# Turning the gathered rows of a routed FFN on VectorE instead of TensorE

**Profiler page.** One profiled execution on the slowest core, in us unless ns is written; L12 is line 12 of the kernel. 1 busy time (PEld: TensorE's weight loads), 2 busy tenths in 40 slices (PEclk: granted clock), 3 DMA queues, 4 the chain that ended last, 5 costly groups with the idle time before them and its releaser, 6 DMA issues. The chain is left out here.

```text
span 2742.8 us, 50937 instructions
## 1 busy us (share of the span) xinstructions
PE 2429.5 (89%) x9260; PEld 1405.8 (51%) x9261; DVE 1798.1 (66%) x7091; ACT 1256.3 (46%) x4239; POOL 997.4 (36%) x1367
## 2 busy tenths in 40 slices
PE   4997999929997997999929994998799999999995
PEld 2554555515554664555515553886355555555552
DVE  4886999959997977999959997767122222222221
ACT  1005999928885206999928885620000000000000
POOL 0104666527774104666537773210111111111110
PEclk9999999959998999999959997999899999999997
DMA  4006888819885006888748884212732462334223
GB/s 155 22 24 202 264 265 265 263 56 307 303 308 192 28 25 214 267 265 264 245 155 303 301 305 142 63 47 106 243 91 46 131 218 46 71 103 128 46 49 76
DMA packets 137625, 452.84 MB, mean 165 GB/s; under 512 B 20849, under 2 KB 44818, under 8 KB 137470
## 3 DMA queue, kind: packets, MB, share of 16 engines
q0 software_dynamic: 69664, 328.90, 38.2%
q1 hardware_dynamic: 67890, 123.14, 13.8%
HBM read 417.66 MB, written 38.30 MB: 166 GB/s over the span
## 5 line engine op out<-in xcount | busy, mean ns | idle before, releaser
L1047 PE MATMUL lg_ps<-hd_parts,lg_ohT 128*128 x2208 | 438.5, 329 | 48.9 <-ACT lg_ohT L1095 27.2
L949 POOL DMA_INDIRECT lg_hse<-hs_table,src_columns x368 | 352.9, 959 | 328.3 <-POOLq L806 123.2
L1147 DVE CUSTOM_DVE_ANT_0 lg_tt<-lg_tt,lg_arow 128x96 f32<-128x96 f32 x2208 | 408.0, 245 | 0.0
L1047 PEld LDWEIGHTS lg_ps<-hd_parts,lg_ohT 128*128 128x128 bf16 x2208 | 208.6, 97 | 307.9 <-issue 190.5
L2621 ACT ACTIVATE h<-h 128x512 f32<-128x512 f32 x46 | 28.9, 629 | 707.0 <-DVE h L2656 707.0
L1051 PE MATMUL lg_ps<-lg_hse,ident 128*128 128x388 f32 x736 | 300.6, 490 | 0.0
L2542 PE MATMUL routed_psG<-expert_weights,h 128*128 x552 | 250.9, 605 | 12.2 <-issue 12.2
L1312 PE MATMUL ag_ps<-expert_weights 128*128 128x388 f32 x736 | 242.1, 492 | 12.9 <-ACT expert_weights L1327 12.7
L1312 PE MATMUL ag_ps<-ag_msg,ag_oh 128*128 128x388 f32 x736 | 242.5, 493 | 11.7 <-DVE ag_msg L1354 11.7
L2577 PE MATMUL routed_psY<-expert_weights,h 128*128 x736 | 246.8, 489 | 2.5 <-DVE h L2670 2.5
L2542 PE MATMUL routed_psU<-expert_weights,h 128*128 x552 | 244.5, 592 | 0.0
(11 more groups left out here) (415 smaller groups left out, 3939.9 us busy)
## 6 DMA issues: line engine op xcount, KB each, us to landing
lg_dstrow<-sorted_dst SPq DMA_DIRECT2D x184, 128.0 KB, 4.9
expert_weights<-in_L_ffn_Wu_dram SPq DMA_DIRECT2D x9, 1536.0 KB, 10.9
expert_weights<-in_L_ffn_Wg_dram SPq DMA_DIRECT2D x9, 1536.0 KB, 14.4
expert_weights<-in_L_ffn_Wd_dram SPq DMA_DIRECT2D x9, 1536.0 KB, 17.2
lg_hse<-hs_table,src_columns POOLq DMA_INDIRECT x368, 5.2
xn_table<-expert_weights SPq DMA_DIRECT2D x11, 384.0 KB, 4.1
hs_table<-proj_row SPq DMA_DIRECT2D x10, 388.0 KB, 2.3
hs_table<-mid_row SPq DMA_DIRECT2D x10, 388.0 KB, 2.4
```

What stands on the lines that cost most here:

```text
L949: self.pool.indirect_dma_start(self.hse[:, k, j, :], None, self.K.hs_tab, bass.IndirectOffsetOnAxis(ap=self.K.srccol[:, 2 * n + j:2 * n + ...
L1047: last = pe.matmul(ps[q][j][:, a, 0:HW], ohT[:, k % ONEHOT_SLOTS, j * P:(j + 1) * P], K.hdp[:, bass.ds(b, 1), part_, a * HW:(a + 1) * HW], ...
L1147: last = dve.tensor_tensor_reduce(out=t4[:, x // HH, cols], in0=t4[:, x // HH, cols], in1=arow[:, x // HH % 2, cols], scale=1.0, scalar=0. ...
```

**Timings so far.**

| | before |
|---|---|
| time, median of 3 runs | 2744.27 us |
| the profiled execution's own time | 2744.51 us |
| its span in the profile | 2742.8 us |
| TensorE (PE) busy, whole span | 2429.5 us (89%) |
| VectorE (DVE) busy | 1798.1 us (66%) |
| ScalarE (ACT) busy | 1256.3 us (46%) |
| GpSimd (POOL) busy | 997.4 us (36%) |
| 1925 to 2720 us, the routed stage: PE busy | 771.42 of 795.00 us |
| the same stretch: DVE, ACT, POOL busy | 176.48, 63.96, 134.91 us |
| the same stretch: granted TensorE clock, DMA share | 0.98 of full speed, 0.37 |

**Task.**

```python
DIM, HID, E, TOPK_E = 768, 512, 16, 4
# xt: (1250, 768); w_full: (1250, 16), zero but for the 4 experts chosen for a token
up  = silu(einsum('td,edh->teh', xt, Wu) + bu)
gt  = einsum('td,edh->teh', xt, Wg) + bg
act = up * gt * w_full[:, :, None]
y   = einsum('teh,ehd->td', act, Wd) + w_full @ bd
sh  = silu(xt @ sWu + sbu) * (xt @ sWg + sbg)      # the shared expert
y   = y + sh @ sWd + sbd
```

**Patch.** The table is gathered in quarter rows of 192 numbers. Partition group a (32 partitions) of the gathered tile holds, in column block j, quarter a of the row of token 32j + t. A DVE transposition of 32 x 32 blocks, one instruction a tile, then leaves quarter a of all 128 rows on partition group a, with the tokens along the free axis. The gate and up weights are loaded so that the partitions hold the matching rows, in four transfers of 32 partitions each for each matrix. The head computes the indices of the quarters with four small matmuls more and a few DVE steps.

```diff
+Q = 4
+QW = DM // Q
-LOADS = 6 * 16
+LOADS = (2 * Q + 4) * 16
...
# the head, GpSimd: rows of tiles 0 and 1
         for k in range(2):
-            pool.indirect_dma_start(K.xe[:, k, :], None, K.xn_tab,
-                                    bass.IndirectOffsetOnAxis(ap=K.pairs[:, k, 0:1], axis=0)).then_inc(K.rows_in[k], 16)
+            for j in range(Q):
+                pool.indirect_dma_start(K.xe[:, k, j * QW:(j + 1) * QW], None,
+                                        K.xn_tab.rearrange("n (q w) -> (n q) w", q=Q),
+                                        bass.IndirectOffsetOnAxis(ap=K.quarter[:, k, j:j + 1], axis=0))\
+                    .then_inc(K.rows_in[k], 16)
...
# the head, TensorE, behind its last product
+        def spread_tokens():
+            pe.wait_ge(self.tokens_made, 1)
+            for j in range(Q):
+                last = pe.matmul(self.psX[:, 0, j * TM:(j + 1) * TM],
+                                 self.members[:, j, :, :].rearrange("p q t -> p (q t)"), self.tokens[:, :],
+                                 start=True, stop=True)
+            last.then_inc(self.tokens_spread, 1)
...
# the head, DVE, while it makes the tables
+        step(dve.tensor_copy(self.which_i[:, :], K.iota_part[:, 0:1]))
+        step(dve.tensor_scalar(self.which_i[:, :], self.which_i[:, :], (P // Q).bit_length() - 1, None,
+                               ALU.arith_shift_right))
+        step(dve.tensor_copy(self.which[:, :], self.which_i[:, :]))
+        step(dve.tensor_copy(self.members[:, :, :, :],
+                             K.ident[:, :].rearrange("p (j a t) -> p j a t", j=Q, a=1).broadcast_to([P, Q, Q, P // Q])))
...
# the head, DVE, at its end
-        step(dve.tensor_scalar(K.pairs[:, :, 0], self.psP[:, 0:TM], K.iota_part[:, 0:1], float(NP), ALU.add, ALU.add))
+        dve.tensor_scalar(self.tokens[:, :], self.psP[:, 0:TM], K.iota_part[:, 0:1], float(NP), ALU.add, ALU.add)\
+           .then_inc(self.tokens_made, 1)
+        dve.wait_ge(self.tokens_made, 1)
+        step(dve.tensor_copy(K.pairs[:, :, 0], self.tokens[:, :]))
         step(dve.tensor_copy(K.pairs[:, :, 1].bitcast(F32), self.psP[:, TM:2 * TM]))
+        dve.wait_ge(self.tokens_spread, 1)
+        step(dve.tensor_scalar(K.quarter[:, :, :], self.psX[:, 0, 0:Q * TM].rearrange("p (j n) -> p n j", j=Q), float(Q),
+                               self.which[:, 0:1], ALU.mult, ALU.add))
         dve.engine_nop().then_inc(self.pairs_made, 1)
...
# load_expert, SyncE
-    for dram, at, n, w in MATRICES:
+    for dram, at, n, w in MATRICES[0:2]:
+        quarters = A["L0_ffn_" + dram][bass.ds(e, 1)].rearrange("e (q k p) n -> q p (e k) n", q=Q, k=n)
+        for q in range(Q):
+            rows = slice(q * P // Q, (q + 1) * P // Q)
+            sp.dma_start(K.W[rows, bass.ds(slot, 1), at:at + n * w].rearrange("p s (k n) -> p (s k) n", n=w),
+                         quarters[q]).then_inc(K.weights_in, 16)
+    for dram, at, n, w in MATRICES[2:]:
...
# routed stage, GpSimd
-                    pool.wait_ge(x_turned, n - 1 + C)
+                    pool.wait_ge(xT_made, n - 1 + C)
...
-                    pool.indirect_dma_start(xe[:, k, :], None, K.xn_tab,
-                                            bass.IndirectOffsetOnAxis(ap=ix[k][:, :], axis=0)).then_inc(x_in[k], 16)
+                    for j in range(Q):
+                        pool.indirect_dma_start(xe[:, k, j * QW:(j + 1) * QW], None,
+                                                K.xn_tab.rearrange("n (q w) -> (n q) w", q=Q),
+                                                bass.IndirectOffsetOnAxis(ap=ix[k][:, j:j + 1], axis=0))\
+                            .then_inc(x_in[k], 16)
...
# routed stage, TensorE
             def first():
-                turn_x(0, 0, 0)
                 up(0, 0, gate(0, 0, 0))
-                turn_x(1, 1, 0)
             def step(n, k, it):
                 s = gate(n, k, it)
                 turn_act(n - 1, 1 - k)
                 up(n, k, s)
-                pe.wait_ge(actT_made, n)
-                pe.nop(nofuse=True)
-                turn_x(n + 1, 1 - k, it + (1 if k else 0))
                 down(n - 1, 1 - k)
...
# routed stage, ScalarE: take_x, the two copies out of PSUM, is gone
# routed stage, DVE
+            def take_x(n, k, it):
+                dve.wait_ge(x_in[k], 16 * Q * it + 16 * Q)
+                dve.nop(nofuse=True)
+                dve.transpose(xT[:, k, :, :].rearrange("p c (j t) -> p j c t", j=Q),
+                              xe[:, k, :].rearrange("p (j c f) -> p j c f", j=Q, c=KC)).then_inc(xT_made, 1)
...
             def first():
+                take_x(0, 0, 0)
+                take_x(1, 1, 0)
                 add_biases(0, 0)
                 multiply(0, 0)
             def step(n, k, it):
                 take_act(n - 1, 1 - k)
+                take_x(n + 1, 1 - k, it + (1 if k else 0))
                 add_biases(n, k)
                 multiply(n, k)
                 add_y(n - 1, 1 - k, it if k else it - 1)
```

More of the change, by code:

```diff
@@ L1729 @@
 NEWTON = ((0.703952253, 0.703952253 * 2.38924456), (0.5, 1.5))
+SHARED_LOADS = 6 * 16
 class Head:
@@ L1799, in __init__ @@
         self.place, self.lane = (sb(n, [P, TOPE, NT], I32) for n in ("place", "lane"))
+        self.tokens_made, self.tokens_spread = sem("tokens_made"), sem("tokens_spread")
+        quarters = Arena(K.quarters)
+        self.members = quarters.take([P, Q, Q, P // Q])
+        self.tokens = quarters.take([P, TM])
+        self.which = sb("which", [P, 1])
+        self.which_i = sb("which_i", [P, 1], I32)
         self.psX = ctx.enter_context(nc.psum_tensor("head_psX", [P, 2, 512], F32))
@@ L1936, in gate @@
             if i == 0:
-                pe.wait_ge(K.shared_in, LOADS)
+                pe.wait_ge(K.shared_in, SHARED_LOADS)
             if i >= 2:
@@ L1999, in pe @@
             sum_pairs_beside(p)
+        spread_tokens()
     def act(self, act):
@@ L2057, in silu @@
             if i == 0:
-                act.wait_ge(K.shared_in, LOADS)
+                act.wait_ge(K.shared_in, SHARED_LOADS)
             else:
@@ L2143, in multiply @@
             if i == 0:
-                dve.wait_ge(K.shared_in, LOADS)
+                dve.wait_ge(K.shared_in, SHARED_LOADS)
             if i >= 2:
@@ L2431, in routed_experts @@
         y_out = [sem(f"y_out{k}") for k in range(2)]
-        x_turned, xT_made, up_made, silu_made, act_made, act_turned, actT_made, y_made, y_taken = (
-            sem("x_turned"), sem("xT_made"), sem("up_made"), sem("silu_made"), sem("act_made"), sem("act_turned"),
+        xT_made, up_made, silu_made, act_made, act_turned, actT_made, y_made, y_taken = (
+            sem("xT_made"), sem("up_made"), sem("silu_made"), sem("act_made"), sem("act_turned"),
             sem("actT_made"), sem("y_made"), sem("y_taken"))
         index_set, place_set, y_free = sem("index_set"), sem("place_set"), sem("y_free")
-        ix = [sb(f"ix{k}", [P, 1], I32) for k in range(2)]
+        ix = [sb(f"ix{k}", [P, Q], I32) for k in range(2)]
         iy = [sb(f"iy{k}", [P, 1], I32) for k in range(2)]
@@ L2470, in gather_pair @@
                     n = 2 * i + k
-                    pool.wait_ge(x_turned, n - 1 + C)
+                    pool.wait_ge(xT_made, n - 1 + C)
                     pool.nop(nofuse=True)
-                    pool.tensor_copy(ix[k][:, :], K.pairs[:, bass.ds(n, 1), 0]).then_inc(index_set, 1)
+                    pool.tensor_copy(ix[k][:, :], K.quarter[:, bass.ds(n, 1), :].rearrange("p n j -> p (n j)"))\
+                        .then_inc(index_set, 1)
                     pool.wait_ge(index_set, n - 1)
                     pool.nop(nofuse=True)
-                    pool.indirect_dma_start(xe[:, k, :], None, K.xn_tab,
-                                            bass.IndirectOffsetOnAxis(ap=ix[k][:, :], axis=0)).then_inc(x_in[k], 16)
+                    for j in range(Q):
[3 more added lines that the diff above has]
+                            .then_inc(x_in[k], 16)
                     if when > 1 or (when, k) == (1, 1):
@@ L2527, in _ @@
         def _(pe):
-            def turn_x(n, k, it):
-                pe.wait_ge(x_in[k], 16 * it + 16)
-                pe.nop(nofuse=True)
[L2532 to L2535, removed]
             def slot_of(n):
@@ L2546, in gate @@
             def gate(n, k, it):
-                pe.wait_ge(xT_made, n + 1)
+                pe.wait_ge(xT_made, n + 1 + C)
+                pe.nop(nofuse=True)
                 pe.wait_ge(act_made, n - 1 + C)
@@ L2609, in _ @@
             act.sem_inc(y_taken, 1)
[L2611 to L2616, removed]
             def silu(n, k):
@@ L2623, in first @@
             def first():
-                take_x(0, 0)
                 silu(0, 0)
-                take_x(1, 1)
             def step(n, k, it):
                 silu(n, k)
-                take_x(n + 1, 1 - k)
             def last(turn):
@@ L2637, in _ @@
         def _(dve):
-            dve.sem_inc(x_turned, C)
+            dve.sem_inc(xT_made, C)
```

(3 more changed lines are left out.)

**Forecast.** The prediction took TensorE to bound the routed stage. Its terms, -36.6 given back, +8 gathers, +2 index steps and +5 load, summed to -21.6 us, about 2723 us; it predicted 2724 us, range 2710 to 2746 us.

**After the run.** The kernel now needs 0.63% less time.

The changed kernel takes 2727.55 us, the median of four runs (2726.33 to 2731.47 us), against 2744.96 us for the kernel before in four runs. The ratio is 0.9937, its 95% interval 0.9924 to 0.9949: 17.4 us faster.

A forecast was written before the change was run, and what follows sets the result against it.

The forecast's parts named there:

- TensorE sets the time, and DVE and GpSimd have room for the new work.: Routed stage: TensorE runs gapless; a tile adds one DVE pass, about 1.0 us, and 3 x 1.33 us on GpSimd.
- 36.6 us given back for the transpositions of 44 tiles: Routed stage, tiles 2 to 45: taking six transpositions of x off TensorE saves 0.83 us a tile, 36.6 us.
- Eight gathers in place of two, ahead of the barrier where the routed stage begins, cost 8 us: End of the head: eight gathers, with two 1.33 us apart before, delay the routed stage by about 8 us.
- 2 us for the index steps: Start: the spreading matmuls and the added DVE steps cost about 2 us.
- 5 us for the load of expert 1's weights, with six more transfers onto 32 partitions each: Start of the routed stage: six more transfers to issue, onto 32 partitions each, may stretch the 20 us load by 5.
- The way to the other side: Half-rate gate and up loads, 13 us more at the start and three later runs: +25 us, 2770 us; chance slower 0.10.

**Why the prediction was right, and which terms were off.**

The main cause of the measured outcome, 17.4 us faster: TensorE bounded the routed stage without a gap, and the change took 0.66 us of transpositions off each of 44 tiles there, 29.0 us; a longer start of the stage took 14.7 us back. Putting six transpositions a tile back on TensorE, alone, made the changed kernel 30.1 us slower (2757.69 us).

- **TensorE sets the time, and DVE and GpSimd have room for the new work.** Right. The DVE transposition takes 0.97 us a tile and the step of a tile is nothing but TensorE's work, 15.90 us. (By the kernel's order a gate product follows the down product of the tile two before it, not of its predecessor; that it follows without a gap holds.) GpSimd's four gathers are 1.25 us apart and end well within it.
- **36.6 us given back for the transpositions of 44 tiles.** This step failed in size: it took the busy time of the transpositions (38.3 us for 46 tiles) for their price. Busy time counts the 0.16 us in which a group overlaps the modelled end of the product ahead of it. The step of a tile went from 16.56 to 15.90 us, so the price is 0.66 us a tile, 44 x 0.66 = 29.0 us.
- **Eight gathers in place of two, ahead of the barrier where the routed stage begins, cost 8 us.** Right in mechanism, 5.6 us in size, as the time from the first gather to SyncE's request for expert 1's weights shows. Six more gathers 1.25 us apart make 7.5 us; with tile 1's four moved behind the barrier the weights were asked for 5.2 us earlier, and the kernel took 2723.43 us in place of 2727.55 us. The first two extra gathers cost next to nothing (11.2 us from first gather to request with four gathers, 10.8 to 11.2 us in three kernels with two): they lay beneath something that held the barrier anyway, most likely the last rows on their way to the table of sums, which no run moved.
- **2 us for the index steps.** Right: the first gather began 2.1 us later. The added DVE steps among the tables took 1.1 us, and from the DVE step that reads the head's last common product to the first gather it is 2.3 us in place of 0.9 us. The 2.1 us are one pair of traces: two kernels with the head's old work, and only the loads cut differently, began that gather 0.7 and 1.8 us later than the kernel before.
- **5 us for the load of expert 1's weights, with six more transfers onto 32 partitions each.** Right, a little small: 7.0 us. In the kernel before, the same cut of the loads alone lengthened the time from the request to tile 1's gate product, which uses the weights, from 20.0 to 27.2 us and the kernel by 7.7 us (2753.11 us); as many pieces over 128 partitions left it at 19.9 us (2746.29 us). So the 32 partitions cost it, and the six more transfers did not. The Trainium skill, "SBUF — State Buffer", section "Door 1: The DMA port swizzle", says that 32 partitions reach 8 of 16 ports; these runs agree that a piece of 32 partitions loads more slowly, though by 7 us and not by the 13 us that the prediction estimated for half the rate of gate and up.
- **The way to the other side**, loads so slow that they also show at three later runs of tiles, did not happen. In the changed kernel TensorE's waits for "issue" ahead of the gate product came to 17.3 us in two waits, 14.73 us at tile 1 and one of 2.58 us; before, the only one behind tile 1's was 3.4 us.

The sum with the measured terms: -29.0 + 5.6 + 2.1 + 7.0 = -14.3 us. The profiled spans differ by 17.6 us. The other 3.3 us lie behind tile 1's gate product. Of them 1.1 us belong to the transpositions too: with six put back on TensorE that stretch grew by 30.1 us and not by 29.0 us, the wait ahead of the last tile's gate product being 3.3 us in place of 2.6 us, as before the change, and the last down product 0.3 us longer. Most of the remaining 2.2 us, 1.9 us, lie in the tail behind the last DVE operation (26.7 us before, 24.8 us after), between the last addition to the table of sums and the output transfer. The change does not touch this code, and yet the tail goes with it: 26.4 to 27.4 us in the three kernels without the change, 24.8 to 25.1 us in the four with it. Why it became shorter stays open.

The forecast sum of -21.6 us went 4.0 us beyond that: the give-back was 7.6 us too large, the charges at the start were 0.3 us too large together (15 us against 14.7 us), and those 3.3 us were not in it (7.6 - 0.3 - 3.3 = 4.0). That the charges agree so well is in part luck: the gathers were put 2.4 us too high and the load 2.0 us too low.

**What to carry to other kernels.**

Read the price of work on a gapless engine from the distance between two like steps, and not from its busy time: here 0.66 us against 0.82 us. When a layout is changed to suit one engine, look at what it does to the transfers that must match it: pieces of 32 partitions cost 7 us at the one load that was waited for, and a row order that lets one transfer fill all 128 partitions (row 6p + c instead of blocks) gave 6.5 us of that back. Work that an idle engine does ahead of a barrier is not free; only what the next stage needs first should stand in front of it.

**What the runs showed of the hardware that was not expected.**

A gather of 128 pieces takes GpSimd about as long for 768 bytes each (964 ns in the routed stage of the changed kernel) as for 3072 bytes (1002 ns before), with 0.30 us between two: quartering the rows multiplies GpSimd's cost by the number of gathers. Only the time from issue to landing fell, from 4.5 to 2.7 us in the median.

The DVE transposition that reads with a stride of six numbers takes 1544 ns in place of 968 ns. It is the one group from 1930 to 2730 us in the changed kernel with the gate and up weights loaded whole again, in a row order that needs this stride:

```profile
L2669 DVE STREAM_TRANSPOSE h<-pen_last 128x768 f32<-128x768 f32 x46 | 71.0, 1544 | 11.0 <-PEq L2415 11.0
```

The Trainium skill, "SBUF — State Buffer", section "Door 1: The DMA port swizzle", notes that an access which leaves a 16-byte line for a new one pays a penalty; six numbers are 24 bytes, so each number read lies in another line, and the 1544 ns agree; no other stride was tried. It cost nothing here, since DVE is not the bound.
